# Weights loaded between row loads, one scatter for the last rows, and background pieces kept off the centring slots

### Which function is being tuned?

```python
h = _L0_tok_ref(0, x, W0, W1, Wo)                      # relu(x W0') * (x W1'), then Wo'
h = concatenate([cls_tok, h], axis=1)                  # 513 rows a batch
h = h + attn(layernorm(h))
h = h + ffn(layernorm(h))

# attn: two score maps per head, causal
att = softmax(q1 k1') - lam[head] * softmax(q2 k2')
y = att @ v                                            # 32 values a head
y = (y - mean(y)) / sqrt(var(y) + 1e-5) * (1 - LAMBDA_INIT)
out = y @ Wc

# ffn: top 8 of 64 experts by sigmoid scores with a bias, in 4 of 8 groups
for e in range(64):
    acc += combine[:, e] * (relu(x @ up_w[e])**2 @ down_w[e])
out = acc + relu(x @ shared_up_w)**2 @ shared_down_w
```

### What does the change do?

Experts 0 to 39 instead of 0 to 31 are loaded during routing. The weights of the other 24 are loaded in twelve pieces (the up or the down weights of four experts, 0.5 MB), each issued behind one row load of pages 8 to 19; ScalarE waits for them one body of eight pages later than before. The 32 rows of the last tile (4 tokens, 8 copies) are written by one DMA to a DRAM tensor and read back onto 32 partitions, with their slot numbers in a column beside them, and one indirect DMA scatters them. In the attention plan the slots 11, 27, 43 and 59 of a batch, which hold the centring, get no background piece, and the pieces are spread over the other slots. The semaphore w_in is renamed small_in.

```diff
+    x_last = nc.dram_tensor("x_last", [B * TOPK, XW], F32, kind="Internal").ap()
...
-            free = [sl for sl in range(SLOTS) if sl not in tail]
+            free = [sl for sl in range(SLOTS) if sl not in tail and (sl - L_Y + 1) % (NQ * HG)]
             todo = early + middle + [("tt", 0, 0), ("tv", 0, 0), ("ty", 0, 0)] + late
             last_to = 0
             for j, (kind, i, dt) in enumerate(todo):
-                earliest = j * (SLOTS - 3) / len(todo)
+                earliest = j * (SLOTS - 7) / len(todo)
...
-        LATE = NX - 32
+        LATE = NX - 24
+        LQ = 4
         late = wres[:, LATE * WC:NX * WC]
         oacc = late[:, 0:NT * D].rearrange("p (t d) -> p t d", d=D)
         xc = late[:, NT * D:NT * D + XB * TOPK * XW].rearrange("p (k j n) -> p k j n", k=XB, j=TOPK)
+        xc_end = NT * D + XB * TOPK * XW
+        xc_last = late[0:B * TOPK, xc_end:xc_end + XW]
...
-            def load_experts(a, z, landed):
+            def load_up(a, z, landed):
                 sp.dma_start(w_of[:, a:z, 0:DC * I].rearrange("p e (c i) -> p e c i", c=DC),
                              up_w[a:z].rearrange("e (p c) i -> p e c i", c=DC)).then_inc(landed, 16)
+
+            def load_down(a, z, landed):
                 sp.dma_start(w_of[:, a:z, DC * I:WC], down_w[a:z].rearrange("e i d -> i e d")).then_inc(landed, 16)
 
             for a in range(0, LATE, 8):
-                load_experts(a, a + 8, early_in)
+                load_up(a, a + 8, early_in)
+                load_down(a, a + 8, early_in)
+
+            last = (NT - 1) % XB
+            sp.wait_ge(xc_sb, NT)
+            sp.wait_ge(id_sb, NT + 1)
+            sp.dma_start(x_last.rearrange("(b j) n -> b j n", j=TOPK), xc[0:B, last, :, :]).then_inc(small_in, 16)
+            sp.wait_ge(small_in, 3 * 16)
+            sp.dma_start(xc_last, x_last).then_inc(small_in, 16)
 
             def load_rows(i, u):
                 sp.dma_start(xg[:, u, 0:D + 1], xs[bass.ds(i * P, P), 0:D + 1]).then_inc(xg_in[u], 16)
 
             for k in range(XB):
-                sp.wait_ge(xc_out[k], 16 * TOPK * len(range(k, NT, XB)))
+                sp.wait_ge(xc_out[k], 16 * TOPK * len(range(k, NT - 1, XB)) + 16 * (k == last))
...
             sp.wait_ge(sup_ps, (B + 1) * NS)
             for i in range(UB):
                 load_rows(i, i)
-            for a in range(LATE, NX, 8):
-                load_experts(a, a + 8, late_in)
...
-            with sp.Fori(1, HALF) as k:
+            LATE_BODIES = 1 + (NX - LATE) // LQ * 2 // UB
+            parts = 0
+            for k in range(1, 1 + LATE_BODIES):
+                for u in range(UB):
+                    sp.wait_ge(y_out[u], k * 16)
+                    load_rows(k * UB + u, u)
+                    if parts < 2 * (NX - LATE) // LQ:
+                        a = LATE + LQ * (parts // 2)
+                        (load_up, load_down)[parts % 2](a, a + LQ, late_in)
+                        parts += 1
+            with sp.Fori(1 + LATE_BODIES, HALF) as k:
...
-            for t in range(NT):
+            def tag(t):
                 m, k = rows[t], t % XB
                 if t >= XB:
                     pool.wait_ge(xc_out[k], 16 * TOPK * (t // XB))
@@ -1271,13 +1293,27 @@
                 pool.wait_ge(pool_c2, 10)
                 nc.gpsimd.tensor_copy(xc[0:m, k, :, IDW:IDW + 1].bitcast(I32).rearrange("p j a -> p (j a)"),
                                       ids[0:m, t, :]).then_inc(id_sb, 1)
+
+            for t in range(NT - 1):
+                k = t % XB
+                tag(t)
+                if t == NT - 2:
+
+                    tag(NT - 1)
+                    pool.wait_ge(slot_sb, NG2)
+                    nc.gpsimd.tensor_copy(xc[0:B, (NT - 1) % XB, :, IDW + 1:IDW + 2].bitcast(I32)
+                                          .rearrange("p j a -> p (j a)"), slot[0:B, NT - 1, :]).then_inc(id_sb, 1)
                 pool.wait_ge(id_sb, t + 1)
                 pool.wait_ge(xc_sb, t + 1)
                 pool.wait_ge(slot_sb, group_of[t] + 1)
                 for j in range(TOPK):
                     nc.gpsimd.indirect_dma_start(
-                        xs[:, :], bass.IndirectOffsetOnAxis(slot[0:m, t, j:j + 1].bitcast(U32), 0),
-                        xc[0:m, k, j, :], None).then_inc(xc_out[k], 16)
+                        xs[:, :], bass.IndirectOffsetOnAxis(slot[:, t, j:j + 1].bitcast(U32), 0),
+                        xc[:, k, j, :], None).then_inc(xc_out[k], 16)
+            pool.wait_ge(small_in, 4 * 16)
+            nc.gpsimd.indirect_dma_start(
+                xs[:, :], bass.IndirectOffsetOnAxis(xc_last[:, IDW + 1:IDW + 2].bitcast(U32), 0),
+                xc_last, None).then_inc(xc_out[(NT - 1) % XB], 16)
...
-            act.wait_ge(late_in, 16 * 2 * ((NX - LATE) // 8))
+            act.wait_ge(late_in, 16 * 2 * ((NX - LATE) // LQ))
```

More of the change, by code:

```diff
@@ L1136, in vit_layer @@
         w_of = wres[:, :].rearrange("p (e n) -> p e n", n=WC)
-        names = """clear_sb pad_sb w_in shared_in early_in late_in sum_sb st_sb2 mv_sb2 veps_sb2 rs_sb2 nmr_sb pool_c2
+        names = """clear_sb pad_sb small_in shared_in early_in late_in sum_sb st_sb2 mv_sb2 veps_sb2 rs_sb2 nmr_sb pool_c2
             x2_sb x2_ps x2t_sb rw_ps rw_sb logit_ps sig_sb route picked_sb before_sb rank_ps slot_sb w8_sb
@@ L1142, in vit_layer @@
             xt_ps xgt_sb wst_sb up_ps relu_sb hid_sb2 down_ps y_sb2 yacc_sb""".split()
-        (clear_sb, pad_sb, w_in, shared_in, early_in, late_in, sum_sb, st_sb, mv_sb, veps_sb, rs_sb, nmr_sb, pool_c2,
+        (clear_sb, pad_sb, small_in, shared_in, early_in, late_in, sum_sb, st_sb, mv_sb, veps_sb, rs_sb, nmr_sb, pool_c2,
          x2_sb, x2_ps, x2t_sb, rw_ps, rw_sb, logit_ps, sig_sb, route, picked_sb, before_sb, rank_ps, slot_sb, w8_sb,
@@ L1177, in _ @@
                 if b == 0:
-                    sp.dma_start(rw_raw[0:NX, :], router_w).then_inc(w_in, 16)
-                    sp.dma_start(bias[:, :], correction_bias.partition_broadcast(P)).then_inc(w_in, 16)
+                    sp.dma_start(rw_raw[0:NX, :], router_w).then_inc(small_in, 16)
+                    sp.dma_start(bias[:, :], correction_bias.partition_broadcast(P)).then_inc(small_in, 16)
             for src, dst in ((h_dram, acc), (o_dram, oacc)):
@@ L1458, in choose @@
                 dve.wait_ge(sig_sb, g + 1 + (z == NT))
-                dve.wait_ge(w_in, 2 * 16)
+                dve.wait_ge(small_in, 2 * 16)
                 dve.wait_ge(pool_c2, 10)
@@ L1653, in _ @@
             pe.wait_ge(pool_c2, 7)
-            pe.wait_ge(w_in, 2 * 16)
+            pe.wait_ge(small_in, 2 * 16)
             for c in range(DC):
```

### Where does the old version spend its time?

How to read it: one execution, slowest core, us unless ns; L and a number is a source line. 1 busy time by engine, 2 the same in 40 slices (tenths; PEclk the granted TensorE clock), 3 DMA queues, 4 the chain that set the end, 5 groups by cost and what they waited for, 6 DMA issues and landing times. The chain is left out here.

```text
span 1373.7 us, 22731 instructions
## 1 busy us (share of the span) xinstructions
PE 1025.6 (75%) x6216; PEld 748.4 (54%) x6216; DVE 881.9 (64%) x2473; ACT 696.7 (51%) x2071; POOL 423.0 (31%) x434
## 2 busy tenths in 40 slices
PE   6888879999898997888877464444433999877780
PEld 5547545776456774466655352322223787766670
DVE  3337896778878778788789178885011444456666
ACT  2146556555565655656656123332313777666670
POOL 1000120111201111111121125777752676655560
PEclk9899999999999999998988756776666999999995
DMA  9195346723366342661220192222247555666654
GB/s 226 62 313 177 120 142 242 239 82 133 117 214 208 95 135 91 214 217 55 70 62 17 56 344 82 106 103 109 106 157 230 163 178 177 201 214 195 194 165 185
DMA packets 158829, 212.77 MB, mean 155 GB/s; under 512 B 33658, under 2 KB 113153, under 8 KB 156686
## 3 DMA queue, kind: packets, MB, share of 16 engines
q1 hardware_dynamic: 140810, 174.87, 40.3%
q0 software_dynamic: 15616, 34.72, 6.9%
q10 hardware_dynamic: 2312, 2.10, 0.5%
HBM read 110.34 MB, written 109.62 MB: 160 GB/s over the span
## 5 line engine op out<-in xcount | busy, mean ns | idle before, releaser
L552 ACT ACTIVATE pr<-ps,negm 128x128 f32<-128x128 f32 (+3 forms) x512 | 265.4, 525 | 238.8 <-DVE negm L781 238.6
L781 DVE TENSOR_REDUCE negm<-ps 128x2 f32<-128x256 f32 (+3 forms) x256 | 209.1, 817 | 64.3 <-PE ps L977 64.1
L1285 POOL DMA_INDIRECT y_rows<-x2t x192 | 189.6, 987 | 141.1 <-ACT x2t L1359 73.2
L431 POOL TENSOR_TENSOR ysq<-y 128x512 f32<-128x512 f32 (+1 forms) x20 | 20.8, 1039 | 570.7 <-DVE y L735 570.7
L975 PE MATMUL ps<-k,q 128*128 128x128 f32 (+3 forms) x512 | 182.3, 416 | 17.1 <-ACT pr L552 12.5
L1278 POOL DMA_INDIRECT x_pages<-wres,slot x136 | 132.7, 975 | 66.2 <-issue 36.2
L790 DVE SCALAR_TENSOR_TENSOR pr<-pr,coef 128x128 f32<-128x128 f32 (+3 forms) x256 | 149.5, 585 | 2.3
L1350 ACT COPY hsh<-wres 128x512 f32 x192 | 118.8, 619 | 61.2 <-issue 55.1
L987 PE MATMUL ps<-ident,pr 128*128 128x128 f32 x640 | 123.8, 295 | 26.8 <-DVE att_t L799 25.7
L1766 PE MATMUL ps<-hsh,hid 128*128 128x256 f32 x384 | 128.1, 416 | 20.0 <-DVE hid L1612 16.1
L1753 PE MATMUL ps<-ident,x2t 128*128 128x128 f32 x384 | 81.3, 295 | 67.7 <-DMA x2t<-x_pages 67.6
(11 more groups left out here) (268 smaller groups left out, 1809.3 us busy)
## 6 DMA issues: line engine op xcount, KB each, us to landing
x_pages<-empty_row SPq DMA_DIRECT2D x48, 544.0 KB, 4.8
x2t<-x_pages SPq DMA_DIRECT2D x192, 128.5 KB
head_scratch<-qs SPq DMA_DIRECT2D x32, 512.0 KB, 3.9
head_scratch<-ks SPq DMA_DIRECT2D x32, 512.0 KB, 4.3
q<-head_scratch SPq DMA_DIRECT2D x128, 128.0 KB, 2.8
k<-head_scratch SPq DMA_DIRECT2D x64, 256.0 KB, 3.4
xraw<-in_x_dram SPq DMA_DIRECT2D x4, 2048.0 KB, 10.4
wres<-in_L_ffn_up_w_dram SPq DMA_DIRECT2D x8, 1024.0 KB, 11.8
```

What stands on the lines that cost most here:

```text
L552: e = nc.scalar.activation(pr[:, n % 2, m, po[i]:po[i] + nk], score_view(i)[:, m, :], ACT.Exp, bias=negm[:, n % 2, i, m:m + 1], accum_out= ...
L781: nc.vector.tensor_reduce(negm[:, n % 2, i, :], score_view(i), AX_X, ALU.max, negate=True).then_inc(max_sb, 1)
L1285: nc.gpsimd.indirect_dma_start(ys[:, :], bass.IndirectOffsetOnAxis(xg[:, u, IDW:IDW + 1].bitcast(U32), 0), y[:, i % WB, :], None, bounds_c ...
```

### How long did it take before?

| | |
|---|---|
| median of 3 runs | 1381.07 us (1379.17 to 1382.45) |
| the profiled execution's own time | 1375.41 us |
| its span in the trace | 1373.7 us |
| PE (TensorE matmul) busy | 1025.6 us, 75% |
| DVE (VectorE) busy | 881.9 us, 64% |
| ACT (ScalarE) busy | 696.7 us, 51% |
| POOL (GpSimd) busy | 423.0 us, 31% |
| DMA | 212.77 MB, mean 155 GB/s |

### Did it help?

Change in run time: -1.2%.

The changed kernel took 1360.71 us (median of 4 runs, 1359.58 to 1368.18) against 1380.12 us (median of 4 runs, 1372.96 to 1382.45) for the kernel before: a ratio of 0.9879, 95% interval 0.9836 to 0.9922, or 17 us (11 to 23). The forecast was 1356 us, a gain of 25 us; 1360.71 lies in its range, but the gain is about two thirds of the forecast. The profiled execution of the changed kernel took 1368.18 us, the slowest of the four, with a span of 1366.4 us and a mean granted clock of 0.868; a run at 0.881 took 1360.33 us. So the traces are compared stage by stage, and the sum is taken from the timed runs.

What follows compares the result with a forecast made beforehand. It took row loads queued behind late weights to hold up the page loop, and TensorE and VectorE to be near their limit in attention. Gains of 15 + 8 + 2 = 25 us gave 1356 us, range 1346 to 1370 us.

Steps and rivals of the forecast that it cites:

- Its term: Expert layer's page loop: weight pieces behind row loads and 2 MB moved to routing gain 15 us net.
- the part given back: Page loop: weights loading beside the pages slow them, giving back 6 us, at most 9.
- an eight-page lead of the row loads: Page loop: row loads issued eight pages ahead absorb some of the up to 9 us of slower pages.
- The scatter's term: Ahead of the page loop: one scatter replaces eight, DRAM round trip hidden, saving seven times 1.18, 8 us.
- The attention term: Attention stage: centring no longer meets a piece on VectorE; pieces only move to neighbouring slots; 2 us gained, several either way.
- The rival that the forecast named: Attention: closed slots make an unbroken run of pieces, some 30 us longer over four batches, 1388 us; slower given 4%.

### Why the time fell in the range, and which terms missed

The forecast was 1356 us: 15 us gained by the weight loads, 8 by the single scatter, 2 by the attention plan. The kernel took 1360.71 us, 17 us less than before by the ratio (0.9879, 0.9836 to 0.9922, or 11 to 23 us). The time lies in the range of 1346 to 1370 us, but the gain of 25 us does not lie in that interval; the two terms that missed were both too hopeful, and the range held because it reached 14 us above the forecast. Each part was timed alone against the kernel before: the weight loads 1367.78 us (ratio 0.9923), the scatter 1370.02 us (0.9939), the attention plan 1382.21 us (1.0031). That is 10.6 and 8.4 us gained and 4.3 us lost, 14.7 in all, inside the interval of the whole.

**The main cause** of the gain is the weight loads. Before, one block of 8.4 MB of weights stood in SyncE's queue between the eighth and the ninth row load, and TensorE waited 21.00 us for the ninth. With eight experts loaded earlier and the rest in twelve pieces behind row loads, the scatter of page 6, the first that the wait held up, follows that of page 0 by 8.6 us instead of 30.2. Two things shrink the same wait: with only the eight experts moved the kernel took 1370.26 us (ratio 0.9935) and the wait was 14.94 us; with only the order changed, all 32 experts in pieces, it took 1370.57 us (0.9934). Timed, both together (0.9923) are hardly more than either, and the three intervals overlap. In the traces page 64 comes 4.4 to 6.3 us earlier by the smaller block, 6.5 to 8.5 by the order and 10.6 to 12.5 by both; the spans stand for the four traces with the old page loop. How the 10.6 us divide is therefore known from single traces, not from times.

**Its term was too large**: 15 us forecast, 10.6 measured (7.4 to 13.8). The wait did go, and was sized about right: page 6 comes 20 to 22 us earlier, and the wait was 19.2 to 20.6 us in three other kernels with the old page loop, so the 21.00 of the forecast was the longest of four. What was undersized is the part given back: 6 us forecast, out of "up to 9", because an eight-page lead of the row loads was to absorb some. By page 24 the gain of 20 to 22 us is down to 10.5 to 12.2, so 9 to 11 us are given back (each kernel with the old loop compared by itself), and with the weight loads alone TensorE's waits for rows add up to 10.3 us in ten pieces while the weights load. By these figures the lead absorbed none of it. While the pieces load, the DMA engines are full (a share of 1.05 and 347 GB/s between 1030 and 1040 us of the changed kernel), and the scatters of results take 6.0 us to land (median, with the weight loads alone), against 2.4 us once the pieces are through. A buffer's next row load waits for such a scatter, so the lead shrinks as well; how much of the 10 us this makes is not shown. The Trainium skill's page "DMA: Bandwidth & Descriptors", in "Issuing engines are not separate DMA queues", has the DMAs of SyncE and GpSimd end on the same 16 engines and interleave; that GpSimd's scatters take 6.0 instead of 2.4 us beside SyncE's loads agrees with it.

**The scatter's term was right**: seven times 1.18 is 8.3 us, 8 in the forecast and 8.4 measured (5.8 to 11.0). In the trace of the kernel with the scatter alone the stretch from the start of routing to the first row load is 223.0 us, against 230.4 to 232.5 in six kernels with eight scatters. The 32 rows were written to DRAM and the read back was issued 2.6 us later, all under the eight scatters of the tile before, as forecast.

**The attention term had the wrong sign**, and the step behind it failed: "the pieces only move to neighbouring slots, and none is removed", hence 2 us gained. Moving pieces is not neutral. The plan is two edits of opposite sign. Closing the centring slots and keeping the spacing gave 1371.86 us, ratio 0.9943 (0.9922 to 0.9963), 8 us faster, though only slots 43 and 59 lose a piece (27 had none, 11 keeps its fixed one). The tighter spacing (57/47 slots a piece instead of 61/47), the only other edit, takes some 12 us back. Slots 27 to 63 take 104.1 us before, 101.95 with closed slots and 105.7 with the whole plan; times three batches that is 6.4 us less and 4.9 us more.

What the closing saves is mostly a wait. For a q or k projection VectorE (L636) needs TensorE's matmuls and then ScalarE's copy, and in most slots it stands idle for them: 1.48 us in slots 43, 51, 55 and 59, where the copy also stands behind exponentials of 512 columns, and 0.5 to 1.12 us in the other slots that hold one. The closed plan puts two of the eight such projections of a batch into slots 44 and 60, right behind the centring, where VectorE has the centring's work to do, and there it does not wait at all. So closing slot 43 shortens it from 5.36 us (5.79 on average in the trace of the kernel before) to 3.20, and lengthens slot 44 only from 2.66 to 3.26. In all, VectorE waits 28.0 us for these copies before (26.7 in the other four kernels with the old plan), 17.9 with closed slots and 26.2 with the whole plan, whose spacing leaves 60 empty, gives 44 to a value projection and puts all eight projections where VectorE waits.

The centring is not what makes a slot costly: a projection adds 2.2 us to slot 59, which has the centring (5.36 less 3.19), and 2.2 between slot 31, empty, and slot 55, both without it (3.82 less 1.66). Nor is it 512 columns alone: slot 52, with 128, takes 3.63 us with a q projection and 1.19 in the whole plan, where it is empty. These lengths also depend on what the neighbouring slots hold. The longer waits are 8.3 of the 12 us that the spacing takes; for the rest there are only the lengths of slots, as 31 and 35, which got a piece and went from 1.66 to 2.91 and from 1.67 to 3.49 us, and how it divides is not settled.

The rival that the forecast named, closed slots that push the pieces into an unbroken run and make attention longer, has the sign of the whole plan, but at 4 us in net and not 30. The longer runs of pieces (slots 28 to 39, for one) come from the spacing; the closing alone made the kernel faster.

### What carries over to other kernels?

Find the transfers that stand between a loop's first loads and its next ones, and put big loads in pieces behind the small ones that the loop waits for; count with a full DMA engine giving part of the wait back, here about half of it, and do not count on loads issued ahead to absorb that. Before background work is moved between slots, look for what its consumer has to do meanwhile: here VectorE waited 1.48 us for a projection in one slot, and not at all one slot further, where it still had the centring's work. When a change holds several edits, time them one at a time, also the two lines of one hunk: here they were worth 8 us less and 12 us more, and the sum looked like a small loss. The closed slots with the old spacing were not timed together with the weight loads and the scatter; by the parts that would be the faster kernel.

### What did the runs show of the hardware?

The lengths of most slots are the same from kernel to kernel to a hundredth of a microsecond: slot 59 took 5.36, 5.35, 5.35, 5.35 and 5.36 us in five kernels with the old plan, so what a plan does to one slot can be read from one trace each. The stage as a whole can't: from the first to the last maximum it took 660.7 to 665.1 us in the same five.

VectorE's combination of 128x512 (L790), with two inputs in SBUF, took 0.74 us as a rule and 1.42 us where GpSimd's square of 128x512 ran beside it: in the kernel with closed slots one started at 197.87 us, and the square ran from 197.70 to 198.74. The Trainium skill's page "SBUF — State Buffer", in "SBUF: two separate sides", has such a VectorE operation and a GpSimd one take turns at a port pair that they share, the later one blocked until the earlier is done; the 0.68 us by which this one is longer is less than the 0.87 us that the square had left to run, so the trace agrees that one holds the other up and shows somewhat less than the whole. In the trace of the kernel before 15 of these combinations took over 1.3 us, for 16 centrings, so the 0.7 us is paid with nearly every one.
